# Experts of a fused layer: token and hidden transposes placed inside the matmul groups, row gather ahead of three weight loads, y reloads on ScalarE's DMA queue

## The edit

Seven things are done. (1) The hidden transposes of chunk c-1 stand between the two matmul halves of group c, no longer after them, and DVE's HTB copy of chunk c-1 stands ahead of the product of chunk c. (2) The next block's token transposes follow group 1, no longer group 3. (3) The gather of block n+2 is issued between the first and the second W13 load of block n+2; before, the gather of block n+1 was issued after all four of its W13 loads. (4) The y reloads are issued by ScalarE after its last Silu of the shared expert; before, by SyncE, between its stores. (5) Silu's buffer lies outside YB; HTB and OSB still lie in it. (6) ScalarE begins the experts without the wait for the `out` stores; DVE's first HTB copy and ScalarE's first OSB copy have that wait now. (7) TensorE's one wait for 30 finished y units is split over the first four matmul halves (27 to 30).

```diff
-    sb("SILH", [128, 2, 512], BF16, 5120)
-    sb("HTB", [128, 16, 128], BF16, 7168)
-    sb("OSB", [128, 1024], F32, 11264)
+    sb("SILH", [128, 2, 512], BF16, 14176)
+    sb("HTB", [128, 16, 128], BF16, 5280)
+    sb("OSB", [128, 1024], F32, 9376)
...
@@ post_sync
-    SY.wait_ge(S["tr"], 16)
-    for q in range(4):
-        load_y(q)
     for q in range(32):
         k, h = second_row(q)
         SY.wait_ge(S["y2"], q + 1)
         SY.dma_start(out=o3[k][:, 512 * h:512 * h + 512],
                      in_=E["YB"][:, q % 4, :]).then_inc(S["out"][q % 4], 16)
-        if 2 <= q < 30:
-            load_y(q + 2)
...
@@ post_act, after the last silu
+    AC.wait_ge(S["tr"], 16)
+    for s in range(8):
+        AC.wait_ge(S["yst"][s], 32)
+    y3 = E["yscr"].rearrange("(r p) d -> r p d", p=128)
+    for q in range(32):
+        k, h = second_row(q)
+        if q >= 4:
+            AC.wait_ge(S["out"][q % 4], 16 * (q // 4))
+        AC.dma_start(out=E["YB"][:, q % 4, :],
+                     in_=y3[k][:, 512 * h:512 * h + 512]).then_inc(S["yb"][q % 4], 16)
...
@@ experts_pool
     for n in range(NB):
-        if 1 <= n < NB - 1:
-            GP.wait_ge(S["xt"], n + 1)
-            gather(n + 1)
...
         if n + 2 < NB:
             for c in range(4):
+                if c == 1:
+                    GP.wait_ge(S["xt"], n + 2)
+                    gather(n + 2)
                 GP.wait_ge(S["a1"], 4 * n + c + 1)
                 load13(n + 2, c)
...
@@ experts_pe
-    TE.wait_ge(S["y2"], 30)
...
             if g >= 2:
                 TE.wait_ge(S["sil"], g - 1)
+            else:
+                TE.wait_ge(S["y2"], 27 + g)
             for dc in range(8):
                 mm = TE.matmul(PS[:, g % 2, :], E["XBT"][:, dc, :],
                                E[f"W13S{s}{c}"][:, dc, 0, :], start=(dc == 0), stop=(dc == 7))
             mm.then_inc(S["a3"], 1)
+            if c >= 1:
+                hidden(n, c - 1)
             if g >= 2:
                 TE.wait_ge(S["hm"], g - 1)
+            else:
+                TE.wait_ge(S["y2"], 29 + g)
             for dc in range(8):
                 mm = TE.matmul(PS[:, 2 + g % 2, :], E["XBT"][:, dc, :],
                                E[f"W13S{s}{c}"][:, dc, 1, :], start=(dc == 0), stop=(dc == 7))
             mm.then_inc(S["a1"], 1)
-            if c >= 1:
-                hidden(n, c - 1)
-        if n + 1 < NB:
-            expert_tokens(nc, E, S, n + 1)
+            if c == 1 and n + 1 < NB:
+                expert_tokens(nc, E, S, n + 1)
...
@@ experts_act
+            if n == 0 and h == 0:
+                AC.wait_ge(S["tokw"], 1)
+                for slot in range(4):
+                    AC.wait_ge(S["out"][slot], 16 * 8)
...
-    AC.wait_ge(S["tokw"], 1)
-    AC.wait_ge(S["y2"], 32)
-    for b in range(4):
-        AC.wait_ge(S["out"][b], 16 * 8)
+    AC.wait_ge(S["hx"], 64)
...
@@ experts_dve
         if n >= 1:
             VE.wait_ge(S["o"], 2 * n)
+        elif c == 0:
+            for slot in range(4):
+                VE.wait_ge(S["out"][slot], 16 * 8)
...
             g = 4 * n + c
+            if c >= 1:
+                hidden(n, c - 1)
             VE.wait_ge(S["sil"], g + 1)
             VE.wait_ge(S["a1"], g + 1)
             VE.tensor_tensor(out=E["SILH"][:, g % 2, :], in0=PS[:, 2 + g % 2, :],
                              in1=E["SILH"][:, g % 2, :], op=ALU.mult).then_inc(S["hm"], 1)
-            if c >= 1:
-                hidden(n, c - 1)
```

More of the change, by code:

```diff
@@ L954, in post_sync @@
     ws = E["wsb"].rearrange("(s p k) d -> s p (k d)", p=128, k=2)
[L956 to L961, removed]
     SY.wait_ge(S["ee"], 1)
```

## The program it belongs to

```python
logits = jnp.einsum('bsd,de->bse', x, Wr) * SCALE
_, idx = jax.lax.top_k(logits + rb, K)                    # K = 2 of 8 experts
w = jax.nn.softmax(jnp.take_along_axis(logits, idx, axis=-1), axis=-1)
w_full = jnp.sum(jax.nn.one_hot(idx, E, dtype=x.dtype) * w[..., None], axis=-2)
h = jnp.einsum('bsd,edh->bseh', x, W1) * jax.nn.silu(jnp.einsum('bsd,edh->bseh', x, W3))
expert_out = jnp.einsum('bseh,ehd->bsed', h, W2)
out = jnp.einsum('bsed,bse->bsd', expert_out, w_full)
hs = jnp.einsum('bsd,dh->bsh', x, Ws1) * jax.nn.silu(jnp.einsum('bsd,dh->bsh', x, Ws3))
out = out + jnp.einsum('bsh,hd->bsd', hs, Ws2)            # D = 1024, H = 2048
```

## Where the time went without the edit

| | before |
|---|---|
| time, median of 3 (lowest to highest) | 2881.63 us (2872.99 to 2888.21) |
| profiled execution, its own time | 2877.97 us |
| span of the profiled slowest core (core 7) | 2875.8 us |
| spans of the 8 cores | 2838.3 (core 6) to 2875.8 us |
| TensorE (PE) busy | 2615.9 us, 91% |
| ScalarE (ACT) busy | 1395.6 us, 49% |
| VectorE (DVE) busy | 944.3 us, 33% |
| GpSimd (POOL) busy | 406.6 us, 14% |
| TensorE's share of the chain that ended last | 78%; DMA 10%; DVE 6% |

### Its profile

One profiled execution on the slowest core, in us unless ns is written; L12 is line 12 of the kernel. 1 busy time (PEld: TensorE's weight loads), 2 busy tenths in 40 slices (PEclk: granted clock), 3 DMA queues, 4 the chain that ended last, 5 costly groups with the idle time before them and its releaser, 6 DMA issues.

```text
span 2875.8 us, 39898 instructions; the slowest of 8 cores (2838.3 to 2875.8 us)
## 1 busy us (share of the span) xinstructions
PE 2615.9 (91%) x13361; PEld 1116.2 (39%) x13361; DVE 944.3 (33%) x1604; ACT 1395.6 (49%) x1451; POOL 406.6 (14%) x446
## 2 busy tenths in 40 slices
PE   4579999999999999999999999779979979999998
PEld 3423333333333333222255444334434434444443
DVE  6423434343343434353475321112212211221221
ACT  4458888888888888998823111001111111111111
POOL 0000000000000000000000000003323323333341
PEclk9789999999999999999989999889989989999999
DMA  9866765636546466663054002862392293474226
GB/s 219 160 108 113 110 115 84 116 61 103 103 81 110 67 110 103 117 143 138 36 185 147 4 1 91 262 221 34 62 346 36 36 338 74 82 236 137 34 37 206
DMA packets 95950, 342.73 MB, mean 119 GB/s; under 512 B 50432, under 2 KB 55072, under 8 KB 83520
## 3 DMA queue, kind: packets, MB, share of 16 engines
q0 software_dynamic: 71008, 265.67, 44.4%
q1 hardware_dynamic: 22976, 74.13, 8.0%
q10 hardware_dynamic: 1776, 0.40, 0.1%
HBM read 803.80 MB, written 161.48 MB: 336 GB/s over the span
## 4 chain that ended last, share of the span: by engine, by line
PE 78%; DMA 10%; DVE 6%; issue 2%; DVEq 2%; ACT 1%; SPq 0%; POOL 0%; ACTq 0%; POOLq 0%
PE PS L681 19%; PE PS L666 10%; PE PS L1537 9%; PE PS L1551 8%; PE PS L1557 8%; PE PS L1042 7%; PE PS L586 5%; DMA XBG<-x2s,TOKW 4%; DMA YB<-yscr 3%; PE PS L600 2%; PE PS L645 2%; DMA XT<-x_kv 1%; DVEq L778 1%; PE PS L1531 1%; DMA out<-YB 1%
## 5 line engine op out<-in xcount | busy, mean ns | idle before, releaser
L739 ACT ACTIVATE PT<-PS,NEGG 128x1024 bf16<-128x1024 f32 x1024 | 1110.0, 1118 | 167.7 <-PE PS L668 107.2
L681 PE MATMUL PS<-PT,VA 128*65 128x512 bf16 x2048 | 638.1, 394 | 42.5 <-DVE RL L772 42.5
L1605 ACT ACTIVATE SILH<-PS 128x512 bf16<-128x512 f32 x156 | 93.1, 597 | 937.0 <-PE PS L1551 777.4
L666 PE MATMUL PS<-QP,KP 64*128 64x512 bf16 x1024 | 395.6, 386 | 8.5 <-ACT PT L739 5.6
L668 PE MATMUL PS<-QP,KP 64*128 64x512 bf16 x1024 | 397.0, 388 | 0.0
L1537 PE MATMUL PS<-W2S,HTB 128*128 128x512 bf16 x1248 | 288.4, 385 | 29.2 <-DVE HTB L1621 29.2
L1629 DVE TENSOR_TENSOR SILH<-PS,SILH 128x512 bf16<-128x512 f32 x156 | 107.8, 692 | 603.4 <-PE PS L1557 584.7
L1551 PE MATMUL PS<-W13S,XBT 128*128 128x512 bf16 x1248 | 296.5, 381 | 1.1 <-DVE YB L1212 1.1
L1557 PE MATMUL PS<-W13S,XBT 128*128 128x512 bf16 x1248 | 295.4, 380 | 0.0
L681 PEld LDWEIGHTS PS<-PT,VA 128*65 128x65 bf16 x2048 | 148.8, 110 | 287.0 <-issue 285.8
L666 PEld LDWEIGHTS PS<-QP,KP 64*128 64x128 bf16 x1024 | 94.7, 93 | 353.5 <-issue 351.7
(11 more groups left out here) (169 smaller groups left out, 2128.1 us busy)
## 6 DMA issues: line engine op xcount, KB each, us to landing
w13b<-w13f POOLq DMA_DIRECT2D x64, 1024.0 KB, 9.0
w2b<-w2f POOLq DMA_DIRECT2D x32, 1024.0 KB, 9.1
XT<-x_kv SPq DMA_DIRECT2D x32, 512.0 KB, 14.4
wsb<-wsf POOLq DMA_DIRECT2D x14, 1024.0 KB, 9.7
SW<-wsb SPq DMA_DIRECT2D x14, 1024.0 KB, 17.5
XY<-x_kv SPq DMA_DIRECT2D x16, 512.0 KB, 5.1
yscr<-XY SPq DMA_DIRECT2D x16, 512.0 KB, 4.4
x2s<-XL SPq DMA_DIRECT2D x16, 512.0 KB, 3.0
```

The source lines that it names most:

```text
L666: TE.matmul(PS[:, b, :], K[0:64, 128 * j:128 * j + 128], Q[0:64, 512 * t:512 * t + 512], start=True, stop=True, tile_position=(0, 0))
L681: mm = TE.matmul(PS[0:65, 4 + a, :], V[:, j, o:o + 65], E["PT"][:, g % 3, 512 * a:512 * a + 512], start=(j == 0), stop=(j == 31))
L739: AC.activation(E["PT"][:, g % 3, :], PS[:, 2 * (g % 2):2 * (g % 2) + 2, :].rearrange("p a q -> p (a q)"), AF.Exp, bias=E["NEGG"][:, P:P + ...
```

## Expected

The prediction took TensorE to bound the expert phase, busy for 96.73 of 100 us. HTB waits 31, gather 25 and border 2 sum to 58 us saved, giving 2824 us, range 2804 to 2850.

## On the chip

New time over old: 0.9871, so faster.

The changed kernel takes 2845.8 us in the median of 4 runs, beside 2884.92 us for the kernel before; the ratio is 0.9871, with a 95% interval of 0.9834 to 0.9907, so it is faster by 27 to 48 us. One of the 4 runs took 3243 us with one die at a clock near 0.80, and one of the 4 of the kernel before took 3040.85 us: in some executions one die runs at a lower clock, and the ratios, intervals and mean spans of this document leave those out, while the medians hold them. The other three took 2831.5, 2841.1 and 2850.5 us.

What follows compares the result with a forecast made beforehand.

Steps and rivals of the forecast that it cites:

- its three terms: Expert phase and its border: 31 us from HTB waits, 25 us from gather waits, 2 us at the border; sum 58 us.
- The hidden transposes: predicted 31 us: Expert blocks: TensorE's 0.82 us wait for HTB goes in each of 39 blocks, about 31 us.
- The clock: Expert phase: TensorE at 99.39 us of 100 kept clock 1.00, so closing the gaps should not cost clock.
- The gather: predicted 25 us: Late row gather where lanes change expert: 25 of the 37 us lost on the slowest core come back.
- three loads, 6 MB, come off the gather's path, worth some 20 us: Gather's path: 6 MB less at 283 GB/s; rows needed two groups earlier, as they are issued earlier.
- The border: predicted 2 us: Start of experts, TensorE's 19.1 us SILH wait: half a group more runs ahead; 2 us in all.
- the first HTB copy still waits for the last stores: Border: HTB still lies in YB, so its copy waits for the last stores; only 2 us gained.
- Its feared cost: Border: late first y reloads fight weight loads, starve DVE some 40 us; with late weights, about 2900 us; slower 0.02.
- the gain of core 7: Slowest core, expert phase: gains of 31, 25 and 2 us; core 6, 37 us shorter, probably loses nearly none to gathers.

Runs made afterwards that it cites:

- the border alone: Parts 4 to 7 of the change (y reloads, Silu's buffer, split waits) on the kernel before: 2871.24 us, ratio 0.9939.

## Looking back

### Why the prediction was right in its sign and range, and wrong in two of its three terms

**The main cause.** The time fell by 1.29% (ratio 0.9871, interval 0.9834 to 0.9907; 37 us, between 27 and 48) because two sources of idle time of TensorE went, or shrank. With hidden transposes in the middle of each group the wait of 0.82 us for HTB in every block is gone and a block lasts 22.06 instead of 23.04 us; put beside a kernel in which only the y reloads, Silu's buffer and the waits at the border were changed, that is worth 28.5 us of the mean core. With the y reloads on ScalarE's queue and Silu's buffer outside YB, TensorE no longer stands 14 to 19 us for SILH in the first block, and the stage ahead of it is 6 us shorter; alone these are worth 20 us of the mean core and gave a ratio of 0.9939 (0.9897 to 0.998). The waits of TensorE that they end or shorten add up to some 22 us (16.1 us a core for SILH and 5.8 for YB), against which 2.3 us a core for HTB and 4.6 us more of gather waits are new. The third part, token transposes and gather moved together, gave nothing: with it undone the mean core took 2810.3 us, with it 2814.3 us, within the spread of the runs.

**Luck in the range.** The sum had 31 + 25 + 2 = 58 us, and 28.5, 0 and 20 us were measured. Had the border been worth its 2 us, the sum would have been some 30 us and the time about 2851 us, just above the range that ended at 2850. The border's gain, to which the prediction gave no price, stood in for most of the 25 us that the gather did not give.

**The hidden transposes: predicted 31 us, measured 28.5.** The prediction took the wait of 0.82 us times the blocks. The period shrank by more, 0.98 us, since the idle time in a trace starts at a modelled end of the matmuls: eight token transposes stood for 1.43 us between their own start and the second product's (2417.65 to 2419.08 us), and now stand for 0.44 us (2213.55 to 2213.99 us). Thirty-eight periods give 37 us; the blocks got shorter by 27.7 us. Of the rest 1.5 us a core went into longer gather waits, and 1 us into the border, where TensorE stands 3.3 us a core for SILH, in place of 2.3 us for HTB; most of the remainder wasn't traced further.

**The clock: right for the expert blocks.** The prediction read from a window with TensorE busy for 99.39 of 100 us at clock 1.00 that closing gaps costs no clock. The changed kernel has a window of 100.00 us of 100 at 1.00. In the blocks, clock is lost around the long gather waits: in the kernel before it was 0.89 over the 80 us of one burst, with one wait of 16.11 us in it.

**The gather: predicted 25 us, measured 0.** The step that failed is "three loads, 6 MB, come off the gather's path, worth some 20 us": the prediction saw that the rows are needed two groups earlier, but set this off against their earlier issue alone. What a late gather waits for is not its own time but the bytes ahead of it in GpSimd's queue, and in a burst in which two lanes change expert one after the other (24 MB of weights, by the sizes of the tiles) these grow from block to block. DMA is saturated meanwhile, in the kernel before for 80 us and in the changed one for 75 us (core 7, the two kernels' windows, columns: length, busy us and instructions of PE, PEld, DVE, ACT and POOL, clock, DMA share, GB/s):

```profile
2075.00:2155.00 80.00, 62.26 (x325) 29.86 (x323) 12.98 (x25) 8.40 (x14) 21.06 (x20) 0.89 0.99 339
```

```profile
2040.00:2115.00 75.00, 61.81 (x318) 29.31 (x315) 12.95 (x23) 7.69 (x13) 20.08 (x19) 0.94 1.01 343
```

That is 27 and 26 MB at 340 GB/s, so a megabyte ahead costs 3 us by estimate. The Trainium skill, "DMA: Bandwidth & Descriptors", section "Specifications", gives about 358 GB/s of HBM for each core; the trace agrees, with 339 and 343 GB/s at a DMA share of 0.99 to 1.01. Section "Two DMAs through the same engine are not ordered" of that page says that the descriptors in one queue of one DMA engine start in order, and the runs agree: moving loads behind the gather without changing the bytes cut its waits from 28.2 to 9.0 us a core. Now the sum can be done as the prediction should have. For the second lane's block the gather had 20 MB ahead of it before (both W13 sets and the first W2 pair) and has 14 MB now: 6 MB less is 18 us, its rows are needed 7 us earlier, which leaves 5 us of the wait of 16.11 us; it fell to 7.78 us. But the next block's gather, which stood 4 MB later, 12 us, in a period of 23 us, and so never waited, now stands 10 MB later, 30 us, in a period of 22 us: it waits 10.33 us. The estimate is good for such differences and not for the landing itself: the gather that was waited for 16.11 us landed 70 us after the burst's first load (2073.84 to 2143.89 us), where 20 MB give 60 us. One wait of 16.11 us became two of 18.1 us together. The two halves can be seen one at a time: with the gather put back behind all four W13 loads and the token transposes left in mid stage the gather waits were 59.6 us a core instead of 28.2 (one execution), and the blocks 38 us longer. So the gather's new place was worth 38 us, and the transposes' new place cost the same. Without any weight loads after the first no wait for rows was left.

**The border: predicted 2 us, measured 20.** The step that failed is that the first HTB copy still waits for the last stores, so that only half a group more, 2 us, runs ahead. The code does have that wait, but the stores come earlier: before, a reload was issued only behind the store of the unit two before it, the last one at 1907.16 us met the W2 loads issued from 1906.73 us, and the last store landed just before 1931.61 us. With the reloads on their own queue the last unit was done at 1890.5 us on the same core (core 7), at once after its last matmul, and nothing there waited for the last stores. On other cores part of the predicted wait is left: with the border alone TensorE stood 4.9 to 6.8 us behind the HTB copy on three cores, and in the changed kernel 6.0 and 7.1 us on two, where it had stood 14 to 19 us on all eight. The prediction named the freer queue and gave it no price. Its feared cost, that the first reloads now start only after the last Silu, beside the weight loads, did not appear: TensorE's waits for YB fell from 16.6 to 10.7 us a core, and the stage is 6 us shorter. The queue and Silu's buffer were not tried apart, so how the 20 us divide between them is not shown; HTB outside YB was not tried either.

**The slowest core.** By the mean core the change is worth 44.6 us, and by the measured time about 37. The prediction took the gain of core 7, which was the slowest and had the longest gather waits (33.5 us); core 7 did gain 62 us. But in the profiled execution after, cores 0 and 1 were at clock 0.69 and 0.68 from 100 to 200 us, where cores 4 and 7 were at 0.81 and 0.80; core 1 reached the shared expert's second product at 1781.8 us, 17.5 us later than in the execution before, and its gather waits rose from 22.4 to 36.7 us. The first of these lies in code that the change doesn't touch, and comes and goes between executions: with the token transposes and the gather at their old places the same two cores came there at 1766 and 1771 us, and with the border alone at 1802 us, that time by a lower clock after 1620 us (shown below). Why a pair of cores loses clock in some executions was not tested.

### What to carry to other kernels

A transfer that everybody waits for, in the same queue as bulk loads, is late by the bytes ahead of it: count them for every block in a burst, not only for the one that waits now, and set them against the time until each is needed. A change that takes bytes off its path and at the same time moves the need forward has two terms of opposite sign, and each has to be priced by the same megabytes and microseconds. A reload issued from the queue that also waits for the work in between looks ahead less far than its buffers allow; a second queue that waits for the buffer alone can take most of a stage out of the way of the next burst, though here it was only measured together with Silu's buffer moved. Where the slowest of eight cores is the metric, gains that are equal on all cores arrive, and one that only helps the core which is slowest at present arrives until the next core is.

### What was not expected of the hardware

- The idle time in the trace ahead of a matmul understates the gap: 0.82 us of wait, taken away, shortened the period by 0.98 us.
- A pair of cores can lose clock with TensorE busy all the time. In the execution with the border alone, from 1600 to 1760 us (core 0, then core 7, columns as above: busy us and instructions of PE, PEld, DVE, ACT and POOL, clock, DMA share, GB/s):

```profile
1600.00:1760.00 160.00, 160.00 (x661) 71.19 (x660) 25.81 (x39) 22.09 (x37) 1.01 (x1) 0.84 0.02 2
```

```profile
1600.00:1760.00 160.00, 160.00 (x775) 76.48 (x773) 31.20 (x47) 26.27 (x44) 1.01 (x1) 1.00 0.02 2
```

Cores 0 and 1 both executed 661 matmuls, where the other six had 760 to 775 at a clock of 1.00; in slices of 20 us their clock is 0.81 from 1640 to 1780 us. It cost them some 30 us: they came to the second product at 1802 us, the others between 1766 and 1775 us. The Trainium skill, "TensorE: Matmul & The Clock Gate", section "Seeing it yourself", tells of a limit on peak current that takes the whole die to 13/16 of the clock, 81.2%, once three of its cores do dense matmuls. The trace agrees in the size, with 0.81; it differs in the reach, since cores 2 and 3 of the same die stayed at 1.00. That this limit is the cause is not shown.
